# Gate/up weight slices loaded from ScalarE's queue instead of SyncE's

## The edit

The function that loaded the slices on SyncE goes, with its wait for the filled bank. ScalarE issues the load itself, right behind its tanh of the job that held the place. The first three slices are still loaded by SyncE.

```diff
-            def load_gate_up(c, f24):
-
-                if f24 >= 3:
-                    filled(sp, MiscJob(c, G_TICK[f24 - 3][0], f"G{f24 - 3}", CH))
-                f = f24 % FT
-                sp.dma_start(gate_up_w[:, f24 % GU_SLOTS, :, :, :], gu_scratch[f]).then_inc(s_gu[f24 % GU_SLOTS], 16)
-
...
-                        for f24, at in enumerate(G_TICK):
-                            if later(at, 1) == (hh, k) and (f24 + 3 < 24 or not (isinstance(c, int) and c == CH)):
-                                load_gate_up(c, f24 + 3)
...
                             for f in range(GU_SLOTS):
-                                load_gate_up(c, f)
+                                sp.dma_start(gate_up_w[:, f, :, :, :], gu_scratch[f]).then_inc(s_gu[f], 16)
...
                     nc.scalar.copy(up_f[:, f24 % 2, :], misc[:, j.bank, TF:])
                     nc.scalar.activation(hid[:, f24 % FT, :], misc[:, j.bank, 0:TF], ACT.Tanh).then_inc(s_gth, 1)
+                    if f24 + GU_SLOTS < 24 or not (isinstance(c, int) and c == CH):
+                        act.dma_start(gate_up_w[:, f24 % GU_SLOTS, :, :, :], gu_scratch[(f24 + GU_SLOTS) % FT]
+                                      ).then_inc(s_gu[f24 % GU_SLOTS], 16)
```

## The program it belongs to

```python
# for each of two directions q; state size 16, 512 channels
xh, z = split(x_q @ in_w.T)
xc = silu(causal_conv4(xh) + conv_b)
dt, B, C = split(xc @ xproj_w.T)
delta = softplus(dt @ dt_w.T + dt_b)
h = h * exp(delta * A) + delta * B * xc      # step by step over the tokens
y = (h . C + xc * D) * silu(z)
hidden_q = y @ out_w.T
# then
x = layernorm(x + concat(hidden_1, hidden_2))
gate, up = x @ w_gate.T / 127, x @ w_up.T / 127   # 1536 hidden features
x = layernorm(x + (silu(gate) * up) @ w_down.T / 127)
```

## The kernel as it stood

| what | value |
|---|---|
| time, median of 3 runs | 5506.99 us (5495.52 to 5524.81) |
| profiled execution, its own time | 5500.23 us |
| its span | 5498.4 us |
| VectorE (DVE) busy | 4579.3 us, 83% |
| TensorE (PE) busy | 3984.4 us, 72% |
| GpSimd (POOL) busy | 3679.8 us, 67% |
| ScalarE (ACT) busy | 2836.4 us, 52% |
| granted TensorE clock, mean | 0.867 |
| chain that ended last, by engine | DVE 26%, PE 22%, POOL 17%, issue 15%, DMA 10%, ACT 5%, SPq 3% |
| gate_up_w loads, SyncE's queue | 384 of 512 KB, 3.9 us from issue to landing (median) |
| dd_rep loads, SyncE's queue | 2048 of 128 KB, 2.8 us from issue to landing (median) |

### Profiler output for the unedited kernel

The page is one execution under the profiler, slowest core; times in us unless marked ns, Lnnn a source line. Parts: engine busy times, 40 slices in busy tenths (PEclk is TensorE's granted clock), DMA queues, the critical chain, the costliest instruction groups (busy, mean ns, idle before and its releaser), DMA issues.

```text
span 5498.4 us, 58147 instructions
## 1 busy us (share of the span) xinstructions
PE 3984.4 (72%) x14592; PEld 2211.0 (40%) x14592; DVE 4579.3 (83%) x4782; ACT 2836.4 (52%) x6114; POOL 3679.8 (67%) x2189
## 2 busy tenths in 40 slices
PE   3347868777686876868777686876868677686777
PEld 0114435344352444435344353443435344353455
DVE  4999888798888889888798888979878798888850
ACT  4555555465554555555465555556545465555431
POOL 4777767676776767767676766767767676776631
PEclk6668989899898988989889898998989899898999
DMA  4454556555465655556555465655546565365644
GB/s 130 150 166 141 159 156 185 158 169 165 136 176 150 188 170 150 158 157 185 158 171 174 126 183 154 181 174 153 159 147 184 158 180 168 121 184 160 175 138 144
DMA packets 336969, 885.12 MB, mean 161 GB/s; under 512 B 57200, under 2 KB 58480, under 8 KB 336560
## 3 DMA queue, kind: packets, MB, share of 16 engines
q1 hardware_dynamic: 336560, 880.54, 54.4%
HBM read 784.90 MB, written 95.42 MB: 160 GB/s over the span
## 4 chain that ended last, share of the span: by engine, by line
DVE 26%; PE 22%; POOL 17%; issue 15%; DMA 10%; ACT 5%; SPq 3%; DVEq 1%; POOLq 0%; ACTq 0%
PE misc L474 20%; DVE dA L926 13%; POOL states L818 10%; DVE states L936 7%; DMA dd_rep<-dd_scratch 4%; DMA down_w<-dn_scratch 4%; POOL tmp L830 3%; DVE misc L976 2%; SPq L400 2%; DMA x_in<-xT_dram 2%; PE y L474 2%; POOL xh L832 1%; ACT dA L629 1%; ACT tmp L652 1%; DVE hid L958 1%
## 5 line engine op out<-in xcount | busy, mean ns | idle before, releaser
L818 POOL TENSOR_TENSOR states<-dd_rep,b_rep 128x1024 f32<-128x1024 f32 x1024 | 2417.7, 2375 | 1216.4 <-DMA dd_rep<-dd_scratch 1203.8
L926 DVE TENSOR_TENSOR_SCAN dA<-dA,carry,states 128x512 f32<-128x512 f32 x2048 | 2602.6, 1278 | 363.2 <-ACT dA L629 246.4
L629 ACT ACTIVATE dA<-dd_rep,a_neg 128x512 f32<-128x512 f32 x2048 | 1332.1, 684 | 1406.5 <-DVE states L936 1071.0
L474 PE MATMUL misc<-xnT,gate_up_w 128*128 128x256 f32 x6144 | 1595.5, 421 | 416.6 <-DVE hid L958 332.1
L474 PEld LDWEIGHTS misc<-xnT,gate_up_w 128*128 128x128 f32 x6144 | 1280.0, 212 | 843.4 <-DVE hid L958 368.9
L936 DVE TENSOR_TENSOR states<-dA,c_rep 128x1024 f32<-128x1024 f32 x1024 | 1233.6, 1205 | 0.2 <-ACT carry L614 0.2
L474 PE MATMUL y<-states,fold 128*32 128x512 f32 x4096 | 654.8, 750 | 772.8 <-DVE states L936 710.5
L474 PE MATMUL misc<-down_w,hid 128*128 128x512 f32 x1536 | 729.6, 624 | 126.1 <-DMA down_w<-dn_scratch 126.1
L474 PE MATMUL misc<-x_in,in_w 128*128 128x512 f32 x1024 | 521.8, 645 | 89.4 <-DMA x_in<-xT_dram 38.1
L474 PEld LDWEIGHTS y<-states,fold 128*32 128x32 f32 x4096 | 124.4, 124 | 1146.3 <-issue 694.2
L474 PEld LDWEIGHTS misc<-down_w,hid 128*128 128x128 f32 x1536 | 300.0, 199 | 526.9 <-issue 436.6
(11 more groups left out here) (58 smaller groups left out, 2697.8 us busy)
## 6 DMA issues: line engine op xcount, KB each, us to landing
dd_rep<-dd_scratch SPq DMA_DIRECT2D x2048, 128.0 KB, 2.8
gate_up_w<-gu_scratch SPq DMA_DIRECT2D x384, 512.0 KB, 3.9
down_w<-dn_scratch SPq DMA_DIRECT2D x192, 1024.0 KB, 6.2
dd_scratch<-dd SPq DMA_DIRECT2D x128, 512.0 KB, 4.6
b_rep<-bc_scratch SPq DMA_DIRECT2D x256, 128.0 KB, 4.2
c_rep<-bc_scratch SPq DMA_DIRECT2D x256, 128.0 KB, 6.2
x_in<-xT_dram SPq DMA_DIRECT2D x32, 512.0 KB, 7.4
res<-x_dram SPq DMA_DIRECT2D x16, 1024.0 KB, 6.0
```

The lines of the kernel that those rows point to most:

```text
L474: return nc.tensor.matmul(out_, lhsT, rhs, start=(k == 0), stop=(k == n - 1), skip_group_check=True)
L629: nc.scalar.activation(dA[:, k % 2, j, :], dd_rep[:, r, 0, :], ACT.Exp, scale=a_neg[:, hh, BLK * b + r, 2 * p + j:2 * p + j + 1]).then_inc ...
L818: nc.gpsimd.tensor_tensor(states[:, k % SLOTS, :, :], dd_rep[:, r, 1, :].unsqueeze(1).broadcast_to([P, 2, T]), b_rep[:, 2 * p:2 * p + 2, : ...
L926: last = nc.vector.tensor_tensor_scan(dA[:, k % 2, j, :], dA[:, k % 2, j, :], states[:, k % SLOTS, j, :], carry[:, hh, BLK * b + r, n1:n1 ...
```

## Timing with the edit

New time over old: 1.0065, so slower.

The changed kernel took 5551.35 us (median of 4 runs, 5542.73 to 5562.09), the kernel before 5505.35 us beside it: 1.0065 times as long, 95% interval 1.0037 to 1.0093. The change is slower by about 46 us.

The account below looks back on a forecast made before the run. VectorE's recurrence, busy 83% of the span, was taken to carry the kernel, with SyncE's DMA queue and TensorE at half boundaries; 32 to 48 us gained less ScalarE's 12 to 30 gave net 20 to 30 us less: 5480 us, range 5405 to 5560.

Parts of the forecast that it names:

- SyncE's waits and issues ahead of x_in go, so x_in comes about 1 us earlier.: Half boundary, SyncE's queue: two gate/up issues of about 0.4 us each stand ahead of x_in; it would go about 1 us earlier.
- The load for the last slice before the boundary comes about 1.5 us earlier.: Before the half boundary: load issued at 2512.64 though ScalarE's evacuation ended at 2510.79; TensorE waits 1.93 us; about 1.5 us earlier.
- Some spread loads of dd_rep gain as much.: Spread dd_rep loads gain as much as the boundary loads; all gains sum to 2 to 3 us a chunk.
- ScalarE pays for 384 issues, 12 to 30 us of which come through.: ScalarE: 384 issues at 0.35 us are 134 us; some 12 us come through, up to 30 us where they crowd.
- The gain that was summed, 32 to 48 us: Earlier slice, x_in and dd_rep loads: 2 to 3 us a chunk, 32 to 48 us in 16 chunks.
- The strongest way to the other side: ScalarE crowded, and slices that come too late for TensorE, 5565 us.: 0.35 us falls fully into half of 24 ticks, late loads stall TensorE: 5 us a chunk; slower by over 0.5%: 0.24.

## Looking back

### Why the prediction was wrong

The prediction was 20 to 30 us less, and the kernel became about 46 us slower (1.0065 times, and 1.0048 in a second comparison). The main cause is that bulk loads came to share the DMA engines with an urgent one at the boundary in the middle of each chunk. The urgent one is x_in, the next input (512 KB), which the first matmuls behind the boundary need at once. The bulk loads are the 512 KB weight slices that follow jobs 9 and 10 of the chunk's 24 gate and up projections, and they are not needed before tick 10 of the second half (a half has 32 ticks). On SyncE's one queue the program order was also an order of urgency: the slice after job 10 was issued behind x_in and came behind it. On ScalarE's queue the slices go out as soon as ScalarE reaches them, and cross beside x_in: between its issue and its landing, averaged over 11 chunks, 1.94 MB crossed on SyncE's queue and 0.95 MB of slices on ScalarE's. When ScalarE issued the loads after jobs 9, 10 and 11 together at tick 1 of the second half, behind the landing of x_in, hardly a byte of a slice crossed beside it (0.00 MB), and the kernel took 0.9952 times the time before; unaltered, on the same chip, 1.0048 times. The last of the three hardly moved by that (issued 20.23 us after the scan at tick 29 instead of 20.79), so two of 24 loads a chunk are worth the whole sign.

The chain of work that ended last runs through this place. At one boundary the transfer of x_in and the matmuls behind it took 8.82 and 10.58 us in the kernel before, 10.85 and 12.28 us in the changed one, and 6.60 and 10.58 us with the loads put off.

*SyncE's waits and issues ahead of x_in go, so x_in comes about 1 us earlier.* This is the step that failed. The issue did come earlier: counted from the start of the scan at tick 29 and averaged over 11 chunks, x_in was issued at 10.65 us instead of 12.11. But it landed at 20.65 instead of 20.34. The slice after job 9, issued ahead of x_in in both kernels, went out at 8.29 instead of 11.48. The one after job 10 was issued 2.1 us behind x_in where it had been 2.5 us behind (at 12.79 instead of 14.62), but on another queue it no longer came behind it: it landed 1.7 us after x_in instead of 4.2 (at 22.37 instead of 24.58). The DMA engines were full throughout (share 1.04 to 1.06), so an earlier issue gave no earlier landing; what counted was which bytes crossed with it. With those loads put off x_in landed at 18.12.

The Trainium skill, on the page "DMA: Bandwidth & Descriptors", section "Issuing engines are not separate DMA queues", states that transfers begun by different engines run on the same 16 DMA engines and interleave, so that a second issuer saves only issue time. The trace agrees: in the transfer of x_in above the two queues together moved 287 GB/s, where the one queue before moved 286 GB/s, and x_in's median time to landing rose from 7.4 to 9.0 us.

*The load for the last slice before the boundary comes about 1.5 us earlier.* Right, even undersized, and worth nothing by itself: the slice after job 8 was issued 2.6 us earlier on average (4.84 instead of 7.47) and landed 2.9 us earlier. TensorE's wait for slices, 24.9 us in all before, vanished, and TensorE then stood longer in front of x_in, on average 3.60 us instead of 0.87. This was the second part of the loss, and a term that the prediction put at nothing: behind that idle time the granted clock fell to half for a part of the next matmuls, in one boundary 0.68 on average over 5.3 us, and the four matmuls on x_in took 3.57 us instead of 1.98. Averaged over 11 chunks, it took 2.78 us instead of 1.82 from the first of them to the start of the next matmul. Late landing and slow matmuls together let the next input projection start 1.9 us later a chunk (27.58 instead of 25.67): 0.3 us from the landing, 1.0 us from these four matmuls, 0.7 us from the down projection's matmuls behind them. The landing and the clock moved together in every run, so no run prices either alone. The scans behind it lose 1.7 us a chunk by one profile and 2.2 by another; times 15 chunks 25 to 33 us, beside a total loss of 46 us in the first comparison and 25 us in the second (the profiled executions of the first lie 62 us apart).

*Some spread loads of dd_rep gain as much.* They lost: GpSimd's wait for them went from 1203.8 to 1268.3 us, and was 1203.8 us again with the loads after jobs 9 to 11 put off.

*ScalarE pays for 384 issues, 12 to 30 us of which come through.* Too high. VectorE's wait for ScalarE was 249.0 us before the scans after 246.4, and 239.8 us before the gate after 225.7; in 23 ticks with ten issues the scans of a chunk took 0.1 us more. The gain that was summed, 32 to 48 us, less this cost leaves 2 to 36 us, wider than the 20 to 30 stated.

*The strongest way to the other side: ScalarE crowded, and slices that come too late for TensorE, 5565 us.* The side was right and the time was near by luck: neither mechanism occurred, and its 5 us a chunk are 80 us in 16 chunks, which lead to 5587 us unless some gain is taken off, of which the prediction says nothing. TensorE's wait for slices went from 24.9 us to nothing. The slices came too early, not too late.

That SyncE's own loads, freed from their waits, crowd x_in was tested as the rival: with the waits and an eighth of each load kept on SyncE and seven eighths of the bytes on ScalarE's queue the kernel took 1.0055 times the time before. With the four loads after jobs 8 to 11 back on SyncE it took 1.0017 times. What stays open: the first profile shows another 2.0 us a chunk at the boundary between chunks, a second profile of the same kernel doesn't, the profiles of the experiments lie between 0.2 and 1.3, and no run settles what it was.

### What to carry to other kernels

A queue that issues in order also ranks its transfers. Before loads are moved to another queue, ask which urgent load they stood behind, and whether the DMA engines are full there (share near 1.0 in the stretches): if so, an earlier issue only lets them push in, as it did here. Put bulk loads behind the urgent one by their place in the program; two loads a chunk, put off by two ticks and by one, made the difference between 0.48% slower and 0.48% faster. Putting them off further, to ticks 5 to 7 and beside the down loads (DMA share 0.94 there), lost it again (1.0038).

### What the runs showed of the hardware

A single load issued from ScalarE's stream took none of ScalarE's time that the trace shows: the record of the issue (2523.07, 0.33 us) lies beside the copy that runs from 2523.02, and ahead of the tanh that precedes it in the program (2523.29). So such a load goes out while the engine still works on instructions ahead of it; here that is harmless, since ScalarE doesn't read the slice. Where nothing else held it, ScalarE's next instruction began 0.10 us before the recorded end of the tanh, and 0.11 us in the kernel before. Three issues in one tick did hold it: with the three loads together, ScalarE stood idle 1.14 us at the boundary shown (its next instruction starts at 2524.63, when the last issue ends at 2524.53), and about as long in all 15 chunks (1.05 to 1.51 us).

One idle time of 4.58 us in front of a matmul cost twice: the wait, and 1.59 us more for the four matmuls behind it (3.57 against 1.98 us), with a granted clock of 0.68 over the 5.3 us that follow.
